# One KiB of unused HBM behind each 16 KiB piece of the adjacency rows

**Profiler page.** The page is one execution under the profiler, slowest core; times in us unless marked ns, Lnnn a source line. Parts: engine busy times, 40 slices in busy tenths (PEclk is TensorE's granted clock), DMA queues, the critical chain, the costliest instruction groups (busy, mean ns, idle before and its releaser), DMA issues.

```text
span 846.4 us, 3158 instructions; the slowest of 8 cores (836.1 to 846.4 us)
## 1 busy us (share of the span) xinstructions
PE 363.0 (43%) x612; PEld 156.2 (18%) x612; DVE 273.3 (32%) x200; ACT 256.2 (30%) x302; POOL 191.1 (23%) x137
## 2 busy tenths in 40 slices
PE   0205353544334343525243444334352524369875
PEld 0102121211111111112111211111110201134354
DVE  0033232333333333323233333333332323343345
ACT  0033232323333333323232333333332323253344
POOL 0992212121212121121212121212121121230001
PEclk9857658565867775667668565857667675669988
DMA  8999999999999999999999999999999999999992
GB/s 276 337 336 342 335 339 340 338 342 332 344 339 341 341 340 334 338 335 339 340 342 332 340 337 344 335 334 341 339 337 341 327 334 341 331 340 340 339 297 80
DMA packets 25940, 278.48 MB, mean 329 GB/s; under 512 B 2880, under 2 KB 3008, under 8 KB 11328
## 3 DMA queue, kind: packets, MB, share of 16 engines
q1 hardware_dynamic: 25488, 277.49, 97.2%
q10 hardware_dynamic: 432, 0.79, 0.3%
HBM read 277.22 MB, written 1.05 MB: 329 GB/s over the span
## 4 chain that ended last, share of the span: by engine, by line
DMA 87%; DVE 8%; SPq 3%; issue 1%; PE 1%; ACT 0%; POOL 0%; DVEq 0%; ACTq 0%; POOLq 0%
DMA row_ring<-rows 87%; DVE sums L330 8%; SPq L195 2%; SPq L208 1%; PE ps L436 1%; SPq L200 0%; POOL rstd L271 0%; DVEq L329 0%; ACT res L316 0%; POOL dis L239 0%; ACT tail_y L295 0%; ACT row_ring L285 0%; DVE res L383 0%; SPq L207 0%; DVE stats L352 0%
## 5 line engine op out<-in xcount | busy, mean ns | idle before, releaser
L393 PE MATMUL ps<-col_ring 128*128 128x512 f32 x424 | 305.4, 887 | 445.6 <-ACT col_ring L295 445.6
L330 DVE TENSOR_REDUCE sums<-row_ring 128x1 f32<-128x2048 f32 (+2 forms) x115 | 256.4, 2230 | 527.6 <-DMA row_ring<-rows 527.6
L285 ACT ACTIVATE row_ring<-row_ring 128x2048 f32<-128x2048 f32 (+2 forms) x115 | 214.6, 1866 | 530.5 <-DMA row_ring<-rows 530.3
L235 POOL TENSOR_TENSOR col_sum<-col_sum,col_ring 128x1024 f32<-128x1024 f32 x56 | 131.1, 2340 | 537.5 <-DMA col_ring<-far_colx 536.3
L393 PEld LDWEIGHTS ps<-col_ring 128*128 128x128 f32 x424 | 119.1, 295 | 630.9 <-issue 630.9
L239 POOL TENSOR_TENSOR dis<-deg,minus_half 128x1 f32<-128x1 f32 x56 | 30.7, 549 | 85.0 <-DVE deg L336 85.0
L393 PE MATMUL ps<-own 128*128 128x512 f32 x64 | 27.6, 592 | 0.0
L295 ACT ACTIVATE col_ring<-col_ring,dis 128x256 f32<-128x256 f32 x53 | 26.1, 493 | 4.0 <-POOL dis L239 4.0
L285 ACT ACTIVATION_READ_ACCUMULATOR row_ring<-row_ring 128x1 f32 x115 | 21.4, 186 | 0.0
L403 PE MATMUL ps<-wt_sb,xt_sb 128*128 128x256 f32 x12 | 5.4, 644 | 25.7 <-DMA xt_sb<-tail_xt 25.7
L285 ACT ACT_TABLE_LOAD x1 | 1.3, 1283 | 46.3 <-DMA row_ring<-rows 46.3
(11 more groups left out here) (29 smaller groups left out, 40.2 us busy)
## 6 DMA issues: line engine op xcount, KB each, us to landing
row_ring<-rows SPq DMA_DIRECT2D x111, 2048.0 KB, 26.4
col_ring<-far_colx SPq DMA_DIRECT2D x53, 640.0 KB, 27.9
own<-own_colx SPq DMA_DIRECT2D x2, 2560.0 KB, 16.3
col_ring<-far_colx SPq DMA_DIRECT2D x3, 512.0 KB, 27.1
row_ring<-rows SPq DMA_DIRECT2D x1, 1024.0 KB, 16.6
out<-res SPq DMA_DIRECT2D x4, 256.0 KB, 2.1
row_ring<-rows SPq DMA_DIRECT2D x1, 512.0 KB, 12.6
row_ring<-rows SPq DMA_DIRECT2D x2, 256.0 KB, 5.4
```

Source lines behind the costliest of these rows:

```text
L235: pool.tensor_tensor(col_sum[:, :], col_sum[:, :], col(j), ALU.add).then_inc(col_sum_done, 1)
L285: act.activation(part, part, ACT.Copy, accum_out=sums[:, j, 1 + 2 * c:2 + 2 * c])\
L330: dve.tensor_reduce(sums[:, j, 2 + 2 * c:3 + 2 * c], row_ring[:, n % SLOTS, width // 2:width], AX_X, ALU.add).then_inc(dve_summed, 1)
L393: ins = pe.matmul(h_ps(h, i), x[:, h * P:(h + 1) * P], columns[:, i * BANK:(i + 1) * BANK], start=first, stop=last)
```

**Timings so far.**

| what | value |
|---|---|
| time, median of 3 runs (lowest to highest) | 837.23 us (834.73 to 838.57) |
| span of the profiled execution, slowest core | 846.4 us (the cores: 836.1 to 846.4) |
| the profiled execution's own time | not recorded apart from its span |
| median span, die 0 and die 1 | 840.0 and 839.6 us |
| busy share of PE, DVE, ACT, POOL | 43%, 32%, 30%, 23% |
| bytes read from HBM by the core | 277.22 MB |
| share of the chain that ended last: DMA, DVE | 87%, 8% |

**Reference program.**

```python
deg = adj.sum(axis=1)
dis = (deg + 1e-8) ** (-0.5)
a_norm = dis[:, None] * adj * dis[None, :]
h = a_norm @ x
out = layernorm(x + h @ W.T + b)      # over the last axis, eps 1e-5
```

**Patch.** The HBM tensor `rows`, of shape [56, 2, 128, 4096], becomes [56, 2, 128, 4352]. The host fills 256 zeros (1 KiB) behind each piece of 4096 floats. The kernel's loads still name columns 0 to 4095 or parts of them, so the same bytes are read, in the same order and into the same SBUF places. The pieces of neighbouring partitions now begin 17 KiB apart in HBM and not 16 KiB, and a chunk is no longer one contiguous 2 MiB stretch.

```diff
+ROW_GAP = 256
...
-    rows = nc.dram_tensor("rows", [FAR, CHUNKS, P, CHUNK], F32, kind="ExternalInput").ap()
+    rows = nc.dram_tensor("rows", [FAR, CHUNKS, P, CHUNK + ROW_GAP], F32, kind="ExternalInput").ap()
...
-            "rows": np.ascontiguousarray(far_rows.transpose(0, 2, 1, 3)),
+            "rows": np.pad(far_rows.transpose(0, 2, 1, 3), ((0, 0), (0, 0), (0, 0), (0, ROW_GAP))),
```

**Predicted.** The prediction took the HBM stream's rate to bound the kernel: 235 MB of row pieces at 338 GB/s, 695 us before and after, plus an unchanged rest, gave about 836 us, with 822 to 850 us as the range.

**Effect.** Change in run time: -0.65%.

The kernel with the gap takes 832.69 us (median of 4 runs, 831.68 to 832.87) against 837.88 us before (4 runs, 834.73 to 838.57): ratio 0.9935, 95% interval 0.9911 to 0.9959, 0.65% faster. In every run on record whose spans are known, the time lies 1.5 to 1.6 us above the span of the slowest core; the profiled execution of before, with 846.4 us, was therefore a longer one than any that was timed, and the sentence ahead of the prediction that spans lie above the measured time does not hold.

A forecast was written before the change was run, and what follows sets the result against it.

The forecast's parts named there:

- no change was thought likeliest: Whole kernel: a time within 0.5% of before had chance 0.47, faster by over 0.5% 0.28, slower 0.25.
- What bounds the kernel: Whole kernel: the HBM stream bounds it, load queue busy 97% of the span, 338 GB/s in the middle.
- Same packets, same bytes: Row loads: pieces stay 16 KiB, so as many packets are expected, and the change removes no byte.
- A step of 17 KiB serves as well as one of 16 KiB: Row loads from HBM: 17 KiB steps should serve about as well as 16 KiB, so 338 GB/s before and after.
- The sum: Whole kernel: 235 MB at 338 GB/s is 695 us before and after, plus an unchanged rest, about 836 us.
- The faster way: Row loads: equal 16 KiB steps of 16 engines collide, the gap spreads them; 2% more rate, 14 us, to 823 us.
- The slower way: Row loads: pieces off 16 KiB boundaries break contiguous 2 MiB reads; 332 not 338 GB/s, 13 us more, to 850 us.

**Why the time fell although no change was thought likeliest.**

**What bounds the kernel: right.** The prediction said that only the rate of the HBM stream sets the end. After the change the load queue is busy 97.4% of the span (97.2% before), the engines' work is the same, and by the packet records the loads ended 4.8 to 5.4 us earlier than without the gap, about what the time fell by.

**Same packets, same bytes: right.** 25,940 packets and 278.48 MB in both profiles.

**"A step of 17 KiB serves as well as one of 16 KiB": wrong.** This was the step that failed, and it put the likeliest time at 836 us, against 832.69 us measured (0.65% faster than 837.88 us). The time lay within the stated range of 822 to 850 us, but that is the width of the range and not its reasons: both of its ends were argued from effects that this layout did not show, as told below. The step rested on one comparison: column panels with 5 KiB pieces streamed at 332 GB/s and row chunks with 16 KiB pieces at 337 GB/s, so the step seemed not to count. Two things were wrong with it. Both kinds of load read contiguous stretches of HBM, each piece right behind the one before, so the comparison held nothing of the kind that the change makes. And it was far too coarse: two windows of 12 and 28 us, which differ by 1.5% and come from one unusually long execution, cannot exclude an effect of 0.3% on the rate, which over 800 us is worth 2.6 us.

**The sum had no term for the end of the stream.** It took 235 MB at one rate and an unchanged rest. But the 16 DMA engines do not finish together: the first and the last of them ended a 2 MiB chunk 10.1 us apart with contiguous pieces (12.1 us in another execution) and 6.7 and 7.0 us apart with the gap. The last 1.4 MB of loads took 9.5 us without the gap and 6.9 and 7.1 us with it, where the steady rate would need 4.2 us. The kernel turns this spread into time: its last piece waits for a ring slot, until the last full chunk has landed from every engine and been summed. From that landing to the last load's it took 5.2 to 5.3 us with and without the gap; from 275 MB to that landing it took 4.7 us without the gap and 2.1 and 2.3 us with it. That is about half of what these executions differ by. With the gap in the last 8 panels alone the last 1.4 MB took 7.4 us and the kernel 838.9 us beside 840.21 us (ratio 0.9977, 0.9959 to 0.9996), although the engines there still ended a chunk 10.2 us apart; the interval is too wide to prove the share of the end by this run alone.

**The faster way named the wrong mechanism and size.** It said that equal 16 KiB steps collide in HBM, that the gap spreads them, and that this could be worth 2% of the rate, 14 us. Steps that are larger powers of two did better, not worse: with pieces 32 KiB apart the kernel took 830.47 us beside 837.75 us (ratio 0.9924), with 64 KiB 831.38 us beside 840.34 us (0.9891). The steady rate rose by 0.3% (342.1 to 343.2 GB/s), not 2%. The slower way, that leaving contiguous 2 MiB reads costs rate, happened in another layout only, and by less than the 2% that was priced: with 64 bytes behind each piece the kernel took 843.31 us beside 840.34 us (1.0032).

**The main cause.** The gap changes where in HBM the pieces begin that the engines read at one time. That makes the stream slightly faster all along (342.1 GB/s without the gap, 343.0 and 343.3 GB/s with it, mean of the cores) and shortens its end (the last 1.4 MB took 9.5 us without, 6.9 and 7.1 us with the gap). In one execution of each layout this is 2.6 us of rate and 2.5 us at the end for the mean core; over all timed runs the mean core gained 3.4 to 4.0 us, and the slowest core, which is the metric, gained the rest by lying 1.3 to 1.6 us above the mean and not 2.9 us.

Shown: the layout alone does it. Another length of the tensor gives nothing (all the unused bytes at its end: 838.04 us, ratio 1.000), and a mere break of the contiguous stretch does not help (64 bytes behind each piece lost time). Not shown: that distance is what counts. It fits that steps of 17 KiB gave 0.9945 and 0.9935, of 32 KiB 0.9924, of 64 KiB 0.9891 and of 1792 KiB 0.9899, the last two on another chip. It does not fit that with contiguous chunks 2.125 MiB apart, neighbouring pieces still 16 KiB apart, the kernel took 835.02 us (0.997; the chunk's engines 7.3 us apart), nor that a gap of 1088 bytes gave only 0.9967 (on a third chip, its interval overlapping those of 1 KiB).

Why there was little to gain is in the packets. A tenth of the 16 KiB row packets take 611 ns or less, which on 16 engines would be 429 GB/s (an estimate, 16 x 16,384 / 611); the mean is 759.3 ns without the gap (all unused bytes at the end) and 756.5 ns with it. The engines show as busy at all times, but the quick packets take a fifth less than the mean one. That this fifth is waiting on HBM is an inference; no faster layout took more than 4 ns of it away (755.7 ns with steps of 1792 KiB, 758.2 ns with 64 KiB). The Trainium skill, HBM Reference, "Specifications (TRN2)", puts a core's share at about 358 GB/s when both cores of a pair stream. By that page of the Trainium skill the 343 GB/s here are about 96% of what can be had, an estimate, and the traces agree in that over 100 to 770 us no layout went past 344 GB/s (up to 348 GB/s in single stretches of 90 us).

The Trainium skill, DMA: Bandwidth & Descriptors, "Latency and other measured facts", reports copies between HBM tensors with row pitches of 512 KiB and more at 207 GB/s and less, and advises a pad of a few KiB or a contiguous layout. No run here had such a pitch of a pure power of two; at 1792 KiB (7 x 256 KiB) the loads from HBM into SBUF kept 343 GB/s, and the contiguous layout, though close, was 0.55% to 1.1% slower than the layouts with steps of 17, 32, 64 and 1792 KiB.

**At the end another limit is near.** Chain of waits on core 3, last 30 us or so, with the unused KiB in place:

```profile
798.96 7.88 PE ps L430 x32
806.83 4.20 PE ps L434 x16
811.03 8.40 PE ps L438 x32
```

and on core 3 of the kernel before, where the last line is the last piece, issued when the last full chunk had been summed:

```profile
796.34 22.21 DMA row_ring<-rows
...
818.64 2.30 DVE sums L330
...
821.01 2.85 DMA row_ring<-rows
```

Before, this core ended on its last row chunks. With the gap, the last loads come early enough that the chain runs through TensorE's final products on this core; on the slowest core it still runs through the loads, by the same three steps:

```profile
790.35 22.07 DMA row_ring<-rows
...
812.51 2.30 DVE sums L332
...
814.88 2.65 DMA row_ring<-rows
```

**What stays open.** What in HBM prefers the one layout to the other was not separated. The 64 byte gap is the riddle: its row packets were the shortest of all (754.4 ns), yet the engines were idle 1.6% of the time; and 1088 bytes had no such idle time (0.1%) but by the ratio half the gain of 1024 (0.9967, on another chip, with overlapping intervals). Where exactly a piece begins may cost something, and a small distance something else; no run separates them.

**What to carry to other kernels.**

When all cores stream and the DMA engines are busy throughout, the order of pieces in HBM can still be worth something, here 0.6% to 1.1%: try the pieces of one load 32 or 64 KiB apart, by interleaving two to four tiles without any padding, before padding a contiguous tile. Look at how far apart the engines finish one load, as the slowest of them sets the end of the stream, most of all where the last load waits for a ring slot that the last full chunk must free; and read the rate over hundreds of microseconds, on a core and a run that are typical, before arguing about a per cent. Look at the last load's issue too: here 5.2 us of the end were a sum and a small load behind one another, in every layout. More slots or another split of the last chunk were not tried. Two streams of like rate say nothing about a layout that neither of them has.

**What the runs showed of the hardware that was not expected.**

- The 16 landings of one 2 MiB load come on the mean 10.1 and 12.1 us apart in two executions of the contiguous layout, 6.7 and 7.0 us with the 1 KiB gap, 5.5 us with steps of 64 KiB.
- A gap of 64 bytes costs 0.32% (0.17% to 0.47%) where one of 1024 bytes gains 0.55% to 0.65%.
- Pieces 1792 KiB apart load as fast as pieces 64 KiB apart (ratios 0.9899 and 0.9891): with 16 KiB pieces nothing was lost by scattering them that widely.
